# ScalarE's statistics of x at other steps, narrow products on quarters of the array, some statistics on VectorE

## The chip, the core and the metric

The kernel runs on one core of a Trainium2 chip. The metric is device time in microseconds, from the median of three runs. A core has five engines that each work through their own instruction list in order: TensorE (PE; its weight loads are shown apart as PEld), VectorE (DVE), ScalarE (ACT), GpSimd (POOL) and SyncE (SP, which only issues transfers here). They meet at semaphores.

## The reference, cut to what matters

```python
# x: 4096 tokens x 512 channels, float32
xn    = layernorm(x)                       # over the 512 channels of a token
dbl   = xn @ x_proj_w.T                    # 128 columns of rank, 16 of B, 16 of C
delta = softplus(dbl[:, :128] @ dt_proj_w.T + dt_proj_b)
h_t   = exp(delta_t * A) * h_(t-1) + (delta_t * xn_t) * B_t   # 512 channels x 16 states
x1    = x + (h_t . C_t) + xn * D
x2    = layernorm(x1)
logits = rms_scaled(x2) @ router_logits    # 8 experts, the two best are taken
out   = x1 + sum over the two experts of weight * ((gelu(x2 @ Wg) * (x2 @ Wu)) @ Wd)
```

## The kernel before

The tokens are cut into 8 **chunks** of 512 (CH); a chunk lies in SBUF as 4 blocks of 128 tokens (TB). A chunk has 64 **steps** (UNITS): 16 states times 4 blocks of 128 channels. At a step `st`, POOL multiplies `dbu` (L615), ACT computes the decay `exp(delta*A)` into a PSUM bank (`decay`, L811), DVE runs the scan over the 512 tokens (`scan`, L969), PE transposes the results of five steps ago (`transpose_h`, L1219), and DVE adds those of six steps ago, weighted with C, to x1 (`accumulate`, L985). There are only two banks for the decay (DAR), so ACT can be two steps ahead of the scan and no more, and a scan waits for its decay. In the first two chunks a half of the sums is formed by ACT and PE instead (`scale` L825, `add_up` L1229).

All engines run through the same loop over steps, and each has numbers that say at which step of a chunk its part of the other work stands. The **prologue** prepares the next chunk while this one is scanned: statistics of x (`stats_x`: a sum and a sum of squares for each block, by two ACT passes with an accumulator, `mean` L726 and `variance` L730), the inverse root on POOL (`inverse_root`, L573 to L578), the normalised `xn` (`norm_x`, L721), its transposition to `u`, and the products with `u`: rank (L1179), B and C together (`project_cb`, 32 columns, L1186), delta (L1208). ACT copies each result out of PSUM; B goes through DRAM (`store_b`, `spread_b`) to be spread over the partitions. The **epilogue** finishes the chunk before: statistics of x1 (`stats_x1`), `norm_x1` (L835), transposition (L1239), copies (L842), the logits (`logits`, 8 columns, L1248), then on DVE the routing, the places and the tables of tiles, then the scatter of the rows (L599).

The experts' work comes in 71 **tiles** of 128 routed rows. A tile is cut into pieces: 8 pieces of gate and up (L1286, 4 products of 128x128 each), one transposition of rows (L1271; from tile 45 on DVE does it, L1004) and 4 pieces of down (L1299). ACT applies gelu (L864, with an ACT table load before and after it, L860 and L866), DVE multiplies gate by up (`gate`, L1091), ACT weighs the result (L872) and POOL adds it to the output (L644). `room` says how many passes of PE a step is taken to have free, and a loop hands the pieces out to the steps by it, so that eight tiles go into each chunk from the third on; 28 tiles are left when the scans end. The last 22 tiles need the routing of the last chunk.

Where a bank of the ring of four is taken and given back, the code says `begin`, `ended`, `full` (wait until written) and `taken_away` (wait until read). These waits hold the whole engine.

Of the kernel before, what the change touches and what calls it, by code (L numbers as in the profile page):

```python
# [12 lines left out]
P = 128  # L13
# [5 lines left out]
def selective_scan_moe_kernel(nc, x, A_log, D, x_proj_T, dt_proj_T, dt_bias, router_logits,  # L19
# [34 lines left out]

    SQ = 32
# [3 lines left out]
    with ctx:  # L59
# [3 lines left out]
        def sem(name):  # L63
# [16 lines left out]
        wr = sb("wr", [P, KB, E])  # L80
        escale = sb("escale", [P, E])
        iota_e = sb("iota_e", [P, E])
        region_of = sb("region_of", [P, E])
        pad_rows = sb("pad_rows", [P, ROW])
        pid = sb("pid", [P, 1])
# [8 lines left out]
        cb = sb("cb", [2 * NS, CH])  # L94
# [3 lines left out]
        lgT = zabs[0:E, 0]  # L98
# [73 lines left out]
            "pads_placed added tag_ready mean_ready mean2_ready down_half rows_turned").split()}  # L172
# [21 lines left out]
        EPI_FIRST = dict(ac_st=3, sp_x1=33, gp_r=13, ac_n=10, gp_rms=14, gp_tag=15, pe_x2=11, ac_x2=12, pe_lgT=14,  # L194
# [5 lines left out]
        PE_RK, AC_RK, PE_CB, AC_CB, PE_CT, AC_CT, SP_B = 37, 41, 42, 46, 47, 48, 47  # L200
# [12 lines left out]
        PE_BASED, PE_BASE, AC_BASE = 2, 56, 57  # L213

# [23 lines left out]
        def room(s):  # L238
# [5 lines left out]
            passes -= 1 * (s - at["pe_x2"] in range(TB)) + 2 * (s - at["pe_lgT"] in range(KB)) + 1.5 * (s == at["pe_rank"])  # L244
            passes -= 1 * (s in range(PE_U, PE_U + 2 * KB, 2)) + 2 * (s - PE_RK in range(KB)) + 2 * (s - PE_CB in range(KB))
# [103 lines left out]
        def take_turn(st, until, *what):  # L349
# [7 lines left out]
                                                                     ("b", 0), ("z", 0, 2), ("z", 0, 3), ("ct", 0)]  # L357
        for i, what in enumerate(head):
            take_turn(i - 2 * UNITS, i - 2 * UNITS, *what)
        for st in range(STEPS):  # L360
# [15 lines left out]
            if c is not None:  # L376
# [5 lines left out]
                for what, first, last in (("rk", PE_RK, AC_RK), ("cb", PE_CB, AC_CB), ("ct", PE_CT, AC_CT)):  # L382
                    if s == first:
                        take_turn(st, st - s + last, what, c)
# [65 lines left out]
        def _(sp):  # L450
# [36 lines left out]
            def store_b(c):  # L487
                taken_away(sp, "cb", c)
                sp.dma_start(b_rows[c * NS:(c + 1) * NS, :], cb[NS:2 * NS, :]).then_inc(S["b_stored"], 16)
# [79 lines left out]
        def _(gp):  # L569
            def inverse_root(which, signal, mid, ready, shifted, count, root=DM ** 0.5):  # L570
# [83 lines left out]
            gp.memset(before[:], 1.0)  # L654
            gp.memset(pad_rows[:], 0.0)
# [22 lines left out]
            for st in range(STEPS):  # L678
# [3 lines left out]
                if c is not None:  # L682
                    if s == at["gp_r"]:
                        inverse_root(1, "var2_ready", "var2_eps_ready", "rstd2_ready", "stats2_ready", c + 1)
# [4 lines left out]
                    if s in range(at["gp_rows"], at["gp_rows"] + TB * TOP_K):  # L689
                        send_rows(c, s - at["gp_rows"])  # L690
                    if c == LAST and s == at["gp_rows"] + TB * TOP_K:
                        gp.wait_ge(S["pad_ready"], 1)
                        for e in range(E):
# [4 lines left out]
                if c is not None:  # L698
                    if s == GP_R:
                        inverse_root(0, "var_ready", "var_eps_ready", "rstd_ready", "stats_ready", c + 1)  # L700
# [12 lines left out]
        def _(ac):  # L713
# [14 lines left out]
            def variance(which, c, t, src, out, signal, ready):  # L728
                ac.wait_ge(S[signal], (c - (which == 0)) * TB + t + 1)
# [46 lines left out]
            def copy_cb(c):  # L776
                full(ac, "cb", c)
                wait(ac, "b_stored", c * 16)
                nc.scalar.copy(cb[:], ring_bank("cb", c)[0:2 * NS, :]).then_inc(free("cb", c), 1)
# [64 lines left out]
            def copy_lgT(c):  # L844
                full(ac, "lgT", c)
                ac.wait_ge(S["delta_ready"], min(c + 2, NC) * KB)
                nc.scalar.copy(lgT, ring_bank("lgT", c)[0:E, :]).then_inc(free("lgT", c), 1)
# [40 lines left out]
            nc.scalar.copy(brep[:, 0], ring_bank("b", 0)[:]).then_inc(free("b", 0), 1)  # L888
            softplus_1(0, 1)
# [8 lines left out]
            for ahead in range(STEPS + AC_AHEAD):  # L898
# [16 lines left out]
                if c is not None:  # L915
                    if s - at["ac_st"] in range(TB + 1):
# [7 lines left out]
                    if s == at["ac_ex"]:  # L924
                        exps(c)
                c, s = prologue(st)
# [472 lines left out]
```

## Time and profile before

| | |
|---|---|
| median of three runs | 1447.0 us (1445.88 to 1449.44) |
| the profiled execution | 1447.75 us, of which 1446.0 us is the span of the profile |
| granted TensorE clock, mean | 0.967 |
| busy share of the span: PE, DVE, ACT, POOL | 90%, 80%, 65%, 69% |
| first scan, last scan begin at | 33.6 us, 1104.6 us |
| the chain that ended last: PE, DVE, POOL, ACT, issue, DMA | 45%, 14%, 12%, 10%, 12%, 5% |

The busy shares are means over three stages. Up to 1106 us the scans run with everything else around them; from 1106 to about 1187 us the last chunk is finished and its rows scattered while PE works on the tiles that are left; from there to the end PE does one tile after the other. A row of the profile's timeline gives the start, the duration, the engine, line, operation and tile, and in brackets how long the engine had been idle before it and for whom it waited.

### The profile page before, as it was taken

The page shows a single profiled execution, that of the slowest core. Times are in us where ns is not written, and L with a number is a line of the kernel's source. Part 1 is how long each engine was busy: PE and PEld are TensorE (multiplying, and loading weights), DVE is VectorE, ACT ScalarE, POOL GpSimd, SP SyncE. Part 2 cuts the span into 40 slices and gives each one's busy share as a digit, 9 for nine tenths or more (in the row PEclk, how much of TensorE's full clock was granted, in tenths as well). Part 3 has the DMA queues.
Part 4 walks back from the last instruction along what each step waited for, and adds up shares of the span by engine and source line. Part 5 has one row for each costly group of instructions (what it writes and reads, how often), then busy time and mean ns, then how long its engine had stood idle before and what let it go on. Part 6 is the DMA issues. An engine that isn't in the chain of part 4 may idle for free.

```text
span 1446.0 us, 25849 instructions
## 1 busy us (share of the span) xinstructions
PE 1302.8 (90%) x8198; PEld 977.6 (68%) x8198; DVE 1162.6 (80%) x1841; ACT 933.5 (65%) x1589; POOL 993.8 (69%) x888
## 2 busy tenths in 40 slices
PE   5688689667999999999999999999979889999996
PEld 2345344435777778777777777678867667888875
DVE  2998898899999998999999999999998444545450
ACT  4778878755796679667967796779556333333332
POOL 4987979877987998799879987998681521111111
PEclk9799899888999999999999999999999989999999
DMA  3112130235796988698869787878896799999995
GB/s 113 45 37 66 45 111 31 84 117 207 231 290 204 313 246 285 214 316 244 282 223 316 243 277 232 301 227 271 294 301 204 265 356 341 355 343 348 343 356 136
DMA packets 153480, 333.05 MB, mean 230 GB/s; under 512 B 32448, under 2 KB 32960, under 8 KB 153344
## 3 DMA queue, kind: packets, MB, share of 16 engines
q1 hardware_dynamic: 137280, 293.31, 58.5%
q0 software_dynamic: 16064, 38.09, 11.4%
q8 instruction: 65, 1.06, 0.3%
q14 instruction: 71, 0.58, 0.1%
HBM read 284.36 MB, written 47.00 MB: 229 GB/s over the span
## 4 chain that ended last, share of the span: by engine, by line
PE 45%; DVE 14%; issue 12%; POOL 12%; ACT 10%; DMA 5%; SPq 2%; DVEq 0%; POOLq 0%; ACTq 0%
PE bank L1286 21%; PE bank L1299 10%; POOL dbu L615 9%; PE bank L1219 6%; DVE h L969 5%; DVE x L985 4%; DMA w_down<-expert_weights 3%; ACT bank L811 2%; PE bank L1248 2%; PE bank L1186 2%; PE bank L1179 1%; PE bank L1208 1%; ACT L860 1%; DMA delta<-expert_weights 1%; ACT rows L835 1%
## 5 line engine op out<-in xcount | busy, mean ns | idle before, releaser
L615 POOL TENSOR_TENSOR dbu<-du,brep 128x512 f32<-128x512 f32 x512 | 671.8, 1500 | 68.3 <-DVE h L969 51.0
L969 DVE TENSOR_TENSOR_SCAN h<-bank,state,dbu 128x512 f32<-128x512 f32 x512 | 648.1, 1275 | 44.1 <-ACT bank L811 43.7
L1286 PEld LDWEIGHTS bank<-xT,w_gu 128*128 128x128 f32 x4544 | 538.6, 193 | 70.1 <-issue 60.2
L1286 PE MATMUL bank<-xT,w_gu 128*128 128x128 f32 x4544 | 558.2, 277 | 15.5 <-ACT u L842 9.0
L811 ACT ACTIVATE bank<-delta,a_neg 128x512 f32<-128x512 f32 x512 | 350.0, 687 | 253.8 <-DVE h L969 252.4
L1219 PEld LDWEIGHTS bank<-ident,h 128*128 128x128 f32 x2048 | 246.5, 146 | 213.1 <-issue 79.1
L1219 PE MATMUL bank<-ident,h 128*128 128x128 f32 x2048 | 324.5, 284 | 72.9 <-DVE x L985 48.0
L985 DVE SCALAR_TENSOR_TENSOR x<-bank,ct,x 128x512 f32<-128x512 f32 x440 | 321.3, 730 | 19.6 <-PE bank L1219 18.1
L644 POOL DMA_INDIRECT out<-ysb,aux x71 | 112.3, 1582 | 251.4 <-ACT ysb L872 201.9
L1299 PE MATMUL bank<-w_down,act 128*128 128x512 f32 x432 | 208.4, 599 | 8.7 <-DMA w_down<-expert_weights 6.5
L1004 DVE STREAM_TRANSPOSE xT<-xt 32x128 f32<-32x128 f32 x416 | 125.8, 302 | 48.3 <-DMA xt<-sorted_rows 43.0
L872 ACT ACTIVATE ysb<-bank,aux 128x512 f32<-128x512 f32 x71 | 48.3, 681 | 154.1 <-PE bank L1299 136.9
L1091 DVE TENSOR_TENSOR act<-act,bank 128x512 f32<-128x512 f32 x71 | 48.6, 684 | 111.5 <-PE bank L1286 110.7
L1299 PEld LDWEIGHTS bank<-w_down,act 128*128 128x128 f32 x432 | 72.8, 191 | 58.8 <-issue 53.7
L866 ACT ACT_TABLE_LOAD x71 | 91.1, 1283 | 1.3
L860 ACT ACT_TABLE_LOAD x71 | 91.1, 1283 | 1.3
L599 POOL DMA_INDIRECT sorted_rows<-rows,slot x64 | 64.2, 1004 | 38.8 <-DVE slot L1048 28.6
L1229 PE MATMUL bank<-xt,ident 128*128 128x512 f32 x144 | 82.0, 654 | 0.0
L864 ACT ACTIVATE act<-bank 128x512 f32<-128x512 f32 x71 | 42.4, 598 | 47.5 <-PE bank L1286 47.0
L1299 PE MATMUL bank<-delta,act 128*128 128x512 f32 x136 | 62.4, 593 | 0.5 <-DMA delta<-expert_weights 0.5
L825 ACT ACTIVATE xt<-bank,ct 128x512 f32<-128x512 f32 x72 | 48.5, 674 | 8.1 <-PE bank L1219 8.0
L573 POOL TENSOR_SCALAR nmr<-mv 128x4 f32<-128x4 f32 x16 | 3.9, 243 | 60.2 <-ACT rows L730 39.6
(149 smaller groups left out, 1033.2 us busy)
## 6 DMA issues: line engine op xcount, KB each, us to landing
w_gu<-expert_weights SPq DMA_DIRECT2D x71, 2048.0 KB, 9.6
w_down<-expert_weights SPq DMA_DIRECT2D x108, 512.0 KB, 8.9
brep<-b_rows SPq DMA_DIRECT2D x127, 256.0 KB, 6.3
xt<-sorted_rows SPq DMA_DIRECT2D x71, 256.0 KB, 6.4
delta<-expert_weights SPq DMA_DIRECT2D x34, 512.0 KB, 9.0
x_in<-x SPq DMA_DIRECT2D x8, 1024.0 KB, 6.3
out<-x SPq DMA_DIRECT2D x8, 1024.0 KB, 12.5
aux<-sorted_rows SPq DMA_DIRECT2D x142, 0.5 KB, 5.8
```

Of the source, the lines that this page charges most:

```text
L615: gp.tensor_tensor(dbu[:, st % BR], du[:, c % 2, k], brep[:, m % BRR], ALU.mult).then_inc(S["dbu_ready"], 1)
L644: gp.indirect_dma_start(out=out, out_offset=bass.IndirectOffsetOnAxis(ap=aux[:, g % AUXR, 0:1].bitcast(I32), axis=0), in_=ysb[:, g % 2], i ...
L811: nc.scalar.activation(da[st % DAR][:], delta[:, c % 2, k], ACT.Exp, scale=a_neg[:, k, n:n + 1])\
L860: nc.scalar.preload_act_table_set("gelu_apprx_tanh_and_others")
L866: nc.scalar.preload_act_table_set("natural_log_exp_and_others")
L969: V.tensor_tensor_scan(h[:, m % HG, k], da[st % DAR][:], dbu[:, st % BR], state[:, n, k:k + 1], ALU.mult, ALU.add).then_inc(S["scan_done"], 1)
L985: V.scalar_tensor_tensor(x1[:, c % 2, t], hT[q % HTR][:], ct[:, c % 2, t, n:n + 1], x1[:, c % 2, t], ALU.mult, ALU.add).then_inc(S["acc_do ...
L1004: last = V.transpose(xT[j * SQ:(j + 1) * SQ, g % 2, :, i * SQ:(i + 1) * SQ], by_square[i * SQ:(i + 1) * SQ, j])
L1219: last = nc.tensor.transpose(hT[q % HTR][:, k * P:(k + 1) * P], h[:, m % HG, k, t * P:(t + 1) * P], ident[:])
L1229: last = nc.tensor.matmul(ring_bank("y", c, t)[:], ident[:], xt[:, t], start=n == 0, stop=n == states(c) - 1)
L1286: last = nc.tensor.matmul(ring_bank(what, g)[:, j * P:(j + 1) * P], w_gu[:, g % 2, k, half * H + j * P:half * H + (j + 1) * P], xT[:, g % ...
L1299: last = nc.tensor.matmul(ring_bank("o", g)[:], act[:, g % 2, k, :], down_w[b][:, k, :], start=k == 0, stop=k == KB - 1)
```

## The change

Six things are changed.

1. The statistics of x of chunks 4 to 7 start 15 steps earlier: at step 61 of the chunk two before (`AC_ST_SOON = -3`) in place of step 12 of the chunk before; POOL's inverse root goes from step 24 to 6, and `norm_x` from steps 22 and 23 (two blocks each) to 8 to 11 (one each).
2. The statistics of x of chunk 2, and those of x1 of chunk 0 and of the last chunk, are taken by DVE (`bn_stats`, `bn_aggr`) at the steps at which ACT took them.
3. `project_cb` and `logits` write the four products over 128 channels each to a quarter of the partitions of the bank (32 each), not accumulated, and are issued at one step (42 and 22, or 15 after chunk 1) in place of one product a step. The router's weights are padded with zeros to 32 columns.
4. The quarters are added by the next product: `transpose_c` and `transpose_logits` become products with `adder` (four 32x32 unit matrices above each other), and a new product `add_b` at step 44 sums B, which ACT copies (`copy_b`, step 45) to a corner of `pad_rows`, from where it is stored. `copy_cb` comes at step 43 in place of 46 and copies 128 partitions.
5. `room` counts two passes for the four products of a kind, and so the pieces of the tiles lie at other steps.
6. At the start, one more memset on POOL, one more reduction on DVE, and `project_cb(0)` in one go ahead of the first product for delta.

```diff
-        EPI = dict(ac_st=3, sp_x1=33, gp_r=14, ac_n=12, gp_rms=15, gp_tag=16, pe_x2=14, ac_x2=15, pe_lgT=19,
+        EPI = dict(ac_st=3, sp_x1=33, gp_r=14, ac_n=12, gp_rms=15, gp_tag=16, pe_x2=14, ac_x2=15, pe_lgT=22,
...
-        PE_RK, AC_RK, PE_CB, AC_CB, PE_CT, AC_CT, SP_B = 37, 41, 42, 46, 47, 48, 47
+        PE_RK, AC_RK, PE_CB, AC_CB, PE_BS, AC_BS, PE_CT, AC_CT, SP_B = 37, 41, 42, 43, 44, 45, 47, 48, 47
...
+        X1_BY_DV = (0, LAST)
+        SOON = range(PE_BASED + 2, NC)
+        AC_ST_SOON, GP_R_SOON, AC_XN_SOON = -3, 6, 8
+        X_STATS = {c: (c - 1) * UNITS + (AC_ST_SOON if c in SOON else AC_ST) for c in range(1, NC)}
...
-            passes -= 1 * (s - at["pe_x2"] in range(TB)) + 2 * (s - at["pe_lgT"] in range(KB)) + 1.5 * (s == at["pe_rank"])
-            passes -= 1 * (s in range(PE_U, PE_U + 2 * KB, 2)) + 2 * (s - PE_RK in range(KB)) + 2 * (s - PE_CB in range(KB))
+            passes -= 1 * (s - at["pe_x2"] in range(TB)) + 2 * (s == at["pe_lgT"]) + 1.5 * (s == at["pe_rank"])
+            passes -= 1 * (s in range(PE_U, PE_U + 2 * KB, 2)) + 2 * (s - PE_RK in range(KB)) + 2 * (s in (PE_CB, PE_BS))
...
             def copy_cb(c):
                 full(ac, "cb", c)
+                if c >= 1:
+                    full(ac, "ct", c - 1)
+                nc.scalar.copy(cb[:], ring_bank("cb", c)[:]).then_inc(free("cb", c), 1)
+
+            def copy_b(c):
+                full(ac, "bs", c)
...
                 wait(ac, "b_stored", c * 16)
-                nc.scalar.copy(cb[:], ring_bank("cb", c)[0:2 * NS, :]).then_inc(free("cb", c), 1)
+                nc.scalar.copy(b_row, ring_bank("bs", c)[0:NS, :]).then_inc(free("bs", c), 1)
...
-                    if s - at["ac_st"] in range(TB + 1):
+                    if s - at["ac_st"] in range(TB + 1) and c not in X1_BY_DV:
                         stats_x1(c, s - at["ac_st"])
...
+                for c in X_STATS:
+                    if st - X_STATS[c] in range(TB + 1) and c != 2:
+                        stats_x(c, st - X_STATS[c])
...
-                        if s == AC_XN + t // 2:
+                        if s == (AC_XN_SOON + t if c in SOON else AC_XN + t // 2):
                             norm_x(c, t)
...
+                    if c in X1_BY_DV and s in range(at["ac_st"] + 1, at["ac_st"] + 1 + TB):
+                        aggregate(1, s - at["ac_st"] - 1, "var2_ready")
...
+                        dv.wait_ge(S["acc_done"], adds((c + 1) * UNITS - TB + t + 1))
+                        stats(x1[:, c % 2, t], t)
...
-            def project_cb(c, k):
-                if k == 0:
-                    begin("cb", c)
-                last = nc.tensor.matmul(ring_bank("cb", c)[0:2 * NS, :], wcb[:, k, :], u[:, k, :], start=k == 0, stop=k == KB - 1)
-                if k == KB - 1:
-                    ended(last, "cb", c)
+            def project_cb(c):
+
+                to = begin("cb", c)
+                for k in range(KB):
+                    last = nc.tensor.matmul(to[k * Q:(k + 1) * Q, :], wcb[:, k, :], u[:, k, :], start=True, stop=True)
+                ended(last, "cb", c)
+
+            def add_b(c):
+                taken_away(pe, "cb", c)
+                to = begin("bs", c)
+                ended(nc.tensor.matmul(to[0:NS, :], adder[:, NS:2 * NS], cb[:], start=True, stop=True), "bs", c)
...
-                    last = nc.tensor.transpose(to[:, t * NS:(t + 1) * NS], cb[0:NS, t * P:(t + 1) * P], ident[0:NS, 0:NS])
+                    last = nc.tensor.matmul(to[:, t * NS:(t + 1) * NS], cb[:, t * P:(t + 1) * P], adder[:, 0:NS], start=True, stop=True)
...
+            def logits(c):
+
+                to = begin("lgT", c)
+                for t in range(TB):
+                    taken_away(pe, "x2", c, t)
+                for k in range(KB):
+                    last = nc.tensor.matmul(to[k * Q:(k + 1) * Q, :], wr_q[:, k, :], x2T[:, :, k, :], start=True, stop=True)
+                ended(last, "lgT", c)
```

ScalarE while chunk 6 begins to be scanned, before: the statistics of x (`xn,mv`, L726 and L730) of chunk 7 stand between the normalisations of x1 (`rows`, L835) and the copies of the transposed x2 (`u`, L842), steps 12 to 17; L811 is the decay.

```order
L835 ACTIVATE rows<-x,nmr,rstd 128x512 x2
L726 ACTIVATE xn,mv<-x_in 128x512
L811 ACTIVATE bank<-delta,a_neg 128x512
L857 COPY xT<-bank 128x512
L835 ACTIVATE rows<-x,nmr,rstd 128x512 x2
L726 ACTIVATE xn,mv<-x_in 128x512
L730 ACTIVATE xn,mv<-x_in,mv 128x512
L811 ACTIVATE bank<-delta,a_neg 128x512
L726 ACTIVATE xn,mv<-x_in 128x512
L730 ACTIVATE xn,mv<-x_in,mv 128x512
L811 ACTIVATE bank<-delta,a_neg 128x512
```

The same statistics now, steps 61 of chunk 5 to 1 of chunk 6 (the decay is L846, the passes L751 and L756), behind the gelu of step 59 (L899) and its table loads.

```order
L895 ACT_TABLE_LOAD
L899 ACTIVATE act<-bank 128x512
L901 ACT_TABLE_LOAD
L846 ACTIVATE bank<-delta,a_neg 128x512 x2
L751 ACTIVATE xn,mv<-x_in 128x512
L846 ACTIVATE bank<-delta,a_neg 128x512
L751 ACTIVATE xn,mv<-x_in 128x512
L756 ACTIVATE xn,mv<-x_in,mv 128x512
L846 ACTIVATE bank<-delta,a_neg 128x512
L864 COPY state<-h 128x4
L892 COPY xT<-bank 128x512
L751 ACTIVATE xn,mv<-x_in 128x512
```

They moved out of the crowded steps 12 to 17 to the end of the chunk before, where only the transposed rows' copy (L892) and a weighing stand between them and the statistics of x1 that follow at step 3.

TensorE in chunk 6 at steps 42 to 45, before: a product for B and C (L1186) at each step, between the transpositions of h (L1219), pieces of tiles (L1286, L1271, L1299) and the first product for delta (L1208).

```order
L1186 MATMUL bank<-u,wcb 32x512
L1219 MATMUL bank<-ident,h 128x128 x4
L1186 MATMUL bank<-u,wcb 32x512
L1286 MATMUL bank<-xT,w_gu 128x128 x4
L1219 MATMUL bank<-ident,h 128x128 x4
L1186 MATMUL bank<-u,wcb 32x512
L1208 MATMUL bank<-dr,wdt 128x512
L1219 MATMUL bank<-ident,h 128x128 x4
L1186 MATMUL bank<-u,wcb 32x512
L1271 MATMUL bank<-ident,xt 128x128 x4
```

The same steps now: the four products in one go (L1245), then `add_b` (L1251) two steps later, which waits for ACT's copy of `cb`.

```order
L1245 MATMUL bank<-u,wcb 32x512 x4
L1348 MATMUL bank<-xT,w_gu 128x128 x4
L1282 MATMUL bank<-ident,h 128x128 x4
L1348 MATMUL bank<-xT,w_gu 128x128 x4
L1333 MATMUL bank<-ident,xt 128x128 x4
L1282 MATMUL bank<-ident,h 128x128 x4
L1251 MATMUL bank<-cb,adder 16x512
L1271 MATMUL bank<-dr,wdt 128x512
```

Four products that stood at four steps now stand at one, pieces of tiles filled the steps that came free, and one product with a wait was added.

VectorE where the scans end, now: the statistics of the last x1 (L993, L997) between the last sums (L1024) and a tile's product of gate and up (L1130); before, none of these rows was there and ACT did them.

```order
L1024 SCALAR_TENSOR_TENSOR x<-bank,ct,x 128x512 x5
L993 BN_STATS st<-x 128x6
L1024 SCALAR_TENSOR_TENSOR x<-bank,ct,x 128x512
L997 BN_AGGR mv<-st 128x2
L993 BN_STATS st<-x 128x6
L1024 SCALAR_TENSOR_TENSOR x<-bank,ct,x 128x512
L997 BN_AGGR mv<-st 128x2
L993 BN_STATS st<-x 128x6
L1130 TENSOR_TENSOR act<-act,bank 128x512
L997 BN_AGGR mv<-st 128x2
```

The last of the four blocks' statistics now stands behind the tile's product L1130 on DVE.

## Rows read from the trace of the kernel before

**Rows 1.** Busy us by stretch, chunks 6 and 7: PE, PEld, DVE, ACT, POOL; clock; DMA.

```profile
825.47:968.90 143.43, 138.87 (x943) 108.97 (x944) 133.92 (x186) 108.49 (x190) 125.59 (x110) 1.00 0.80 258
968.90:1106.00 137.10, 129.26 (x906) 103.64 (x905) 132.22 (x186) 88.96 (x146) 101.42 (x87) 1.00 0.84 275
```

**Rows 2.** Waits of DVE in chunk 6: us in total, times, longest.

```profile
DVE h L969 <- ACT bank L811: 5.0, 8, 1.2
DVE act L1091 <- PE bank L1286: 1.9, 2, 1.0
DVE x L985 <- PE bank L1219: 1.3, 6, 0.2
```

**Rows 3.** Waits of PE in chunk 6.

```profile
PE bank L1299 <- DMA w_down<-expert_weights: 3.0, 2, 1.7
PE bank L1286 <- ACT u L842: 2.2, 1, 2.2
PE bank L1239 <- ACT u L842: 0.6, 1, 0.6
```

**Rows 4.** Timeline of DVE in chunk 6: scans that waited for their decay.

```profile
859.97 1.28 DVE L969 TENSOR_TENSOR_SCAN h<-bank,state,dbu 128x512 f32<-128x512 f32 x1 [0.98 <-ACT bank L811]
864.41 1.28 DVE L969 TENSOR_TENSOR_SCAN h<-bank,state,dbu 128x512 f32<-128x512 f32 x1 [0.58 <-ACT bank L811]
866.78 1.28 DVE L969 TENSOR_TENSOR_SCAN h<-bank,state,dbu 128x512 f32<-128x512 f32 x1 [0.45 <-ACT bank L811]
873.02 1.28 DVE L969 TENSOR_TENSOR_SCAN h<-bank,state,dbu 128x512 f32<-128x512 f32 x1 [0.65 <-ACT bank L811]
...
951.25 1.28 DVE L969 TENSOR_TENSOR_SCAN h<-bank,state,dbu 128x512 f32<-128x512 f32 x1 [1.22 <-ACT bank L811]
```

**Rows 5.** Busy us by stretch: steps 61 to 1, 3 to 7, 14 to 18 around 830 us.

```profile
819.38:829.78 10.40, 8.70 (x56) 6.52 (x55) 9.99 (x12) 7.35 (x11) 10.16 (x10) 1.00 0.98 330
...
831.97:843.14 11.17, 11.17 (x86) 9.63 (x85) 9.97 (x12) 9.76 (x20) 10.89 (x9) 1.00 0.88 265
...
855.19:866.74 11.55, 8.76 (x61) 6.78 (x60) 9.58 (x11) 11.55 (x29) 9.24 (x10) 1.00 0.89 281
```

**Rows 6.** Timeline of ACT: from one block's statistics to the next decay.

```profile
859.87 0.62 ACT L726 ACTIVATE xn<-x_in 128x512 f32<-128x512 f32 x1
...
861.19 0.67 ACT L811 ACTIVATE bank<-delta,a_neg 128x512 f32<-128x512 f32 x1
```

**Rows 7.** The chain that ended last: narrow products, the turn to the last tiles, one tile.

```profile
25.36 1.83 PE bank L1186 x4
...
1129.52 3.53 PE bank L1248 x8
...
1148.86 16.16 DMA delta<-expert_weights
...
1208.40 7.14 PE bank L1286 x64
1215.55 3.44 PE bank L1299 x8
```

**Rows 8.** Timeline of ACT, POOL and PE behind the last scan.

```profile
1114.82 0.63 ACT L726 ACTIVATE rows<-x 128x512 f32<-128x512 f32 x1
...
1120.78 0.24 POOL L573 TENSOR_SCALAR nmr<-mv 128x4 f32<-128x4 f32 x1 [22.79 <-ACT rows L730]
...
1123.63 3.38 PE L1239 MATMUL bank<-ident,rows 128*128 128x128 f32 x16 [3.30 <-ACT rows L835]
```

**Rows 9.** Timeline of DVE behind the last scan.

```profile
1117.36 0.69 DVE L1091 TENSOR_TENSOR act<-act,bank 128x512 f32<-128x512 f32 x1 [1.93 <-PE bank L1286]
...
1134.58 0.19 DVE L1011 TENSOR_TENSOR lg<-bank,rrms 128x32 f32<-128x32 f32 x1 [11.58 <-PE bank L1256]
```

**Rows 10.** Groups of instructions: busy us, mean ns of one, idle before.

```profile
L779 ACT COPY cb<-bank 32x512 f32<-32x512 f32 x8 | 4.5, 565 | 0.1
...
L954 DVE BATCH_NORM_STATS2 st<-x_in 128x6 f32<-128x512 f32 x4 | 2.5, 681 | 6.3 <-DMA x_in<-x 6.3
...
L958 DVE BATCH_NORM_AGGREGATE mv<-st 128x2 f32<-128x6 f32 x4 | 0.4, 159 | 0.0
```

**Rows 11.** Waits of DVE in chunk 1, 146 to 190 us.

```profile
DVE h L969 <- ACT bank L811: 6.4, 9, 2.5
```

**Rows 12.** Timeline of DVE late in chunk 0.

```profile
112.28 1.28 DVE L969 TENSOR_TENSOR_SCAN h<-bank,state,dbu 128x512 f32<-128x512 f32 x1 [2.69 <-ACT bank L811]
```

**Rows 13.** Timeline of ACT late in chunk 1.

```profile
226.80 0.69 ACT L825 ACTIVATE xt<-bank,ct 128x512 f32<-128x512 f32 x1 [1.99 <-PE bank L1219]
```

More of the change, by code:

```diff
@@ L80, in selective_scan_moe_kernel @@
         wr = sb("wr", [P, KB, E])
+        wr_q = sb("wr_q", [P, KB, Q])
+        adder = sb("adder", [P, Q])
         escale = sb("escale", [P, E])
@@ L381, in selective_scan_moe_kernel @@
                     take_turn(st, st + AC_BASE - PE_BASE, "base", c, s - PE_BASE)
-                for what, first, last in (("rk", PE_RK, AC_RK), ("cb", PE_CB, AC_CB), ("ct", PE_CT, AC_CT)):
+                for what, first, last in (("rk", PE_RK, AC_RK), ("cb", PE_CB, AC_CB), ("bs", PE_BS, AC_BS),
+                                          ("ct", PE_CT, AC_CT)):
                     if s == first:
@@ L569, in _, with inverse_root @@
         def _(gp):
-            def inverse_root(which, signal, mid, ready, shifted, count, root=DM ** 0.5):
+            def inverse_root(which, signal, mid, ready, shifted, count, root):
                 gp.wait_ge(S[signal], count * TB)
@@ L654, in _ @@
             gp.memset(before[:], 1.0)
+            gp.memset(wr_q[:], 0.0).then_inc(S["filled"], 1)
             gp.memset(pad_rows[:], 0.0)
@@ L728, in variance @@
             def variance(which, c, t, src, out, signal, ready):
-                ac.wait_ge(S[signal], (c - (which == 0)) * TB + t + 1)
+                before = c - 1 - (which == 0 and c > 2)
+                ac.wait_ge(S[signal], before * TB + t + 1)
                 nc.scalar.activation(out, src, ACT.Square, bias=mv[:, which, t, 0:1], scale=-float(DM) ** -0.5,
@@ L1240, in transpose_x2 @@
                 ended(last, "x2", c, t)
-            def logits(c, k):
-                if k == 0:
-                    begin("lgT", c)
-                    for t in range(TB):
-                        taken_away(pe, "x2", c, t)
-                last = nc.tensor.matmul(ring_bank("lgT", c)[0:E, :], wr[:, k, :], x2T[:, :, k, :], start=k == 0, stop=k == KB - 1)
-                if k == KB - 1:
-                    ended(last, "lgT", c)
+            def logits(c):
[5 more added lines that the diff above has]
+                ended(last, "lgT", c)
             def transpose_logits(c):
@@ L1255, in transpose_logits @@
                 for t in range(TB):
-                    last = nc.tensor.transpose(to[:, t * E:(t + 1) * E], lgT[:, t * P:(t + 1) * P], ident[0:E, 0:E])
+                    last = nc.tensor.matmul(to[:, t * E:(t + 1) * E], lgT[:, t * P:(t + 1) * P], adder[:, 0:E], start=True, stop=True)
                 ended(last, "lg", c)
@@ L1314, in _ @@
                 project_rank(0, k)
-            for k in range(KB):
-                project_cb(0, k)
-                if k == KB // 2 - 1:
-                    time_rank(0, 0)
+            pe.wait_ge(S["adder_ready"], 1)
+            project_cb(0)
+            time_rank(0, 0)
             time_rank(0, 1)
             spread_first()
+            add_b(0)
             time_rank(0, 2)
@@ L1334, in _ @@
                         transpose_x2(c, t)
-                    for k in parts(s, at["pe_lgT"], at["per"]):
-                        logits(c, k)
+                    if s == at["pe_lgT"]:
+                        logits(c)
                     if s == at["pe_lg"]:
```

76 lines of the change are left out of this document (53 added, 23 removed).

## The prediction

> **What bounds the kernel now.** I read the table of stretches first, cut at the scans, since shares over the whole span mix three stages. In chunk 6, which stands for chunks 3 to 6, of 143.43 us PE is busy for 138.87 and DVE for 133.92 [rows 1]: two engines are near full at once, ACT (108.49) and POOL (125.59) are not. So neither alone is the bound; what is to be read is who waits for whom. DVE loses 5.0 us to decays that ACT brings late and 3.2 us to PE (1.9 for a tile's gate and up, 1.3 for transposed h) [rows 2]. PE in turn loses 2.8 us to ACT's copies of x2 and 3.0 us to weights [rows 3], and nothing to DVE. The reader should see a ring: late ACT delays both, and PE's own work delays DVE. Then the timeline of DVE shows where: of the 5.0 us, 2.66 us (0.98, 0.58, 0.45, 0.65) fall between 859 and 873 us, and one more wait of 1.22 at 951 us [rows 4]. The first four lie where ACT is busy for 11.55 of 11.55 us [rows 5], which is where the statistics of x stand. Chunk 7, without a prologue, takes 137.10 us [rows 1].
>
> Behind the last scan the chain of waits is another: ACT's statistics of x1 from 1114.82, POOL's root from 1120.78, PE's transposition at 1123.63 after 3.30 us of idling [rows 8], the logits for 3.53 us [rows 7], the routing on DVE at 1134.58 [rows 9], then the transfers. After that the tiles run at 7.14 + 3.44 = 10.58 us each [rows 7], and what came earlier before them comes out at the end.
>
> **The change, part by part.** The sum is made against the profiled execution, 1447.75 us, which lies 0.75 us above the median.
>
> *Price of four products on quarters.* In the trace one product of 512 columns is two records; two products of 32 columns take 1.83 us, four of 8 columns 3.53 us, so a record takes 0.45 us and four products 3.6, much as at 128 columns (8 records in 3.44) [rows 7]. No row shows two products in different quarters side by side. From below: if all four run together, two records, 0.9 us. From above: nothing overlaps, 3.6 us. I take a middle: PE goes through its list in order, and the second record of a product needs the same columns as its first, so it can begin only when that is through; the next product's first record can go beside it. That makes five slots of eight, 2.25 us. The Trainium skill (TensorE: Matmul & The Clock Gate, Part 3, What overlaps and what doesn't) says that matmuls start and end in program order, which is this case; no run here shows it. Its section Measured speedup vs the span model gives 2.38 times for three products in three column groups; at that efficiency four would take about 1.15 us, an estimate from that page, and the sum would be near the first rival's. The skill also has a rule against the change (TensorEngine Tiling (Array Packing), Key Properties): a change of the tiling mode drains the engine; if a drain took as long as one record, which no row shows, two per group would take back 0.9 of the 1.35 us.
>
> *TensorE, per chunk.* Two groups fall from 3.6 to 2.25 us each, `add_b` costs one product, 0.9, and the eight small products with `adder` are two records in place of one, some 0.3: 1.5 us less (bounds 4.2 less, 1.2 more).
>
> *Statistics of x, chunks 4 to 7.* One block's pair of passes takes 1.32 us on ACT (859.87 to 861.19) [rows 6], 5.3 for four. Taken out of steps 12 to 17, the four waits of 2.66 us go, and with them PE's 2.8 for the copies behind them. They cost again where they land: at steps 61 to 1 ACT is busy for 7.35 of 10.40 us, so 3.05 are free for 5.3 [rows 5], 2.2 too little. A decay may lead by two steps, which hides about 1 us of that; but the statistics of x1 follow at once (9.76 of 11.17 busy [rows 5]), and four normalisations now stand at steps 8 to 11. I take 1.8 us returned, between 0.8 (the lead hides most) and 4 (nothing hidden, the normalisations too). The new order of pieces puts a gelu one step earlier, onto a softplus: the wait at 951 us grows, 0.4. DVE's 3.2 us of waiting for PE: PE has 1.5 + 2.8 us less to do or wait for, and I let 1.5 of the 3.2 go. Sum per chunk: -2.66 + 1.8 + 0.4 - 1.5 = -2.0, four times -8.0. POOL's root, which moves from step 24 to 6, follows the statistics by the same few steps and POOL has 18 us free in a chunk [rows 1], which hides it; were that cover gone, scans would wait for `dbu` behind it, which the bound of 4 takes in.
>
> *The end.* DVE's statistics of the last block stand behind the product at 1117.36 (0.69) [rows 9], and take 0.62 + 0.16 [rows 10]: 1118.9, where POOL began at 1120.78. 1.8 us earlier, and PE's 3.30 of idling shrink by it. Logits 1.3 less, their small products 0.2 more: -2.9. Scatter, weights and tiles follow those two chains and move with them; the 16.16 us for which PE's next weights were under way [rows 7] are those of transfers that begin with the scatter.
>
> *Chunks 0 and 1.* Late in each, one scan waits 2.69 us [rows 12]; in chunk 1 ACT just then waits 1.99 for PE [rows 13], which is at the rank and B/C products. 3.6 us become 2.25 + 0.9: 0.5 each, -1.0. In chunk 1 the statistics of chunk 0's x1 and chunk 2's x move to DVE: eight blocks at 0.62 + 0.10 are 5.8 us more on DVE, against 6.4 us in which it waited for ACT there [rows 11], most of them behind these passes: 0 (from -0.6 to +2).
>
> *The start.* Four B/C products in place of two ahead of the first delta: 2.25 - 1.83 = 0.4; ACT's extra copy of 0.57 [rows 10]; a memset: +1.0. Chunk 2 pays at its end for chunk 4's statistics and wins on its logits, chunk 7 has only the moved pieces: 0.
>
> Sum: -8.0 - 2.9 - 1.0 + 0 + 1.0 = -10.9, so 1436.9 for a run like the profiled one and **1436 us** beside the median.
>
> **The rivals.**
> *All four quarters together* (0.9 us). For it: nothing in the program keeps the products apart, and they write different partitions. Against it: the order of the records. PE saves 4.2 us a chunk and 2.5 of DVE's 3.2 go: -3.0 four times; the end -4.2, chunks 0 and 1 -2.6, the start 0, chunk 2 -1. Sum -19.8: **1427 us**.
> *No overlap* (3.6 us). For it: a record takes as long at 8 and 32 columns as at 128 [rows 7], so width alone buys nothing, and the change doesn't do what it says. PE then has 1.2 us more per chunk and DVE's waits for it stay: -0.5 four times; the end -1.6, chunks 0 and 1 +1.8, the start +2.5: +0.7, **1448 us**.
> *ScalarE gives it back.* The bursts of gelu, statistics of x and of x1 from step 59 to 13 join; 4 us return per chunk in place of 1.8, the rest as forecast: about -2, **1445 us**. For it: 9.76 of 11.17 us are taken already [rows 5].
> *Slower: ACT held at `copy_cb`.* It now stands one step behind the whole burst. If four products take 3.6 us, ACT waits some 2.5 us there with the decay queued behind it, of which its lead hides 1: 1.4 for each of seven chunks, +10, on top of the case without overlap: **1458 us**. It decides from a burst of about 2.3 us on. Against it: the old order had a product at the step ahead of the copy as well, and ACT idled 0.1 us ahead of all eight copies together [rows 10].
>
> **How the numbers follow.** The forecast 0.42 (its own range 1431 to 1441: 0.8 or 4 us returned, PE's waits all or none), all together 0.28, no overlap 0.12, given back 0.10, slower 0.08. 0.3%, about what a measurement here can tell from no change, is 4.3 us: the first two are faster by more, no overlap and given back count as the same, the last as slower: 0.70, 0.22, 0.08. The range takes in the second case with the bound below it and the two near 1446: 1424 to 1446.
>
> **What would show it.** Four records of `wcb` and of `wr_q` starting side by side or not: from first start to last end 0.9, 2.25 or 3.6 us. The waits of DVE for the decay at steps 15 to 22 gone, new ones at steps 62 to 2 and 13 to 16; PE's waits for L842 gone. The period of chunks 3 to 6 at 141.4 (forecast), 140.4 (together), near 143 (rivals). POOL's last root 1.8 us nearer to the last scan. The prediction is wrong if DVE waits elsewhere for as long as before, if PE stands at `add_b` for the copy of `cb`, or if the last tiles wait for weights whose transfers don't come earlier with the routing.

## The result and the profile after

The changed kernel takes 1424.59 us, median of 4 runs (1423.51 to 1426.87), beside 1446.44 us for the kernel before (4 runs, 1444.98 to 1449.44): 0.9848 of it, 95% interval 0.9828 to 0.9869. That is 21.9 us less; 10.9 less was forecast, 1436 us with a range of 1424 to 1446. The profiled execution took 1425.42 us with a span of 1423.7. The table below says where the difference of the two spans, 22.3 us, lies. Each chunk is taken from its first scan to the first scan of the next, in us, from the starts of the scans in the two traces.

| stretch | before | after | difference | forecast |
|---|---|---|---|---|
| up to the first scan | 33.6 | 33.8 | +0.1 | +1.0 |
| chunk 0 | 106.4 | 105.3 | -1.1 | -0.5 |
| chunk 1 | 117.5 | 114.5 | -3.0 | -0.5 |
| chunk 2 | 137.4 | 139.1 | +1.7 | 0 |
| chunks 3 to 6 | 143.3, 144.0, 143.3, 143.4 | 140.0, 140.1, 140.1, 140.1 | -13.7 | -8.0 |
| chunk 7 | 137.0 | 136.0 | -1.0 | 0 |
| behind the last scan | 340.1 | 334.8 | -5.3 | -2.9 |

First the price on which the most hung. The groups of TensorE's instructions, with shapes kept apart, show for the changed kernel the four narrow products of each group (64 records are 8 groups of 8); the columns are count, busy us, mean ns of one, idle us ahead. ScalarE's copy behind them is from the groups of ACT:

```profile
L1311 PE MATMUL bank<-u,wr_q 128*32 128x512 f32 x64 | 8.5, 605 | 0.0
L1245 PE MATMUL bank<-u,wcb 128*32 128x512 f32 x64 | 8.5, 605 | 0.0
...
L1251 PE MATMUL bank<-cb,adder 128*16 128x512 f32 x16 | 8.3, 598 | 0.0
```

```profile
L806 ACT COPY cb<-bank 128x512 f32<-128x512 f32 x8 | 4.7, 583 | 0.0
```

A group of eight records takes 8.5 / 8 = 1.06 us, where four products of 8 columns took 3.53 before [rows 7]. A record lasts as long as ever (605 ns; 604 and 594 for the same products before), so four lie on top of each other, twice. The idle column is 0.0: neither a product nor the copy behind it waits.

The stretches of chunks 6 and 7 answer to [rows 1] (PE, PEld, DVE, ACT, POOL busy, then the granted clock, the DMA share, GB/s):

```profile
812.80:952.86 140.06, 135.44 (x952) 108.57 (x952) 133.06 (x187) 107.62 (x185) 125.75 (x110) 1.00 0.82 264
952.86:1088.86 136.00, 126.40 (x902) 102.61 (x902) 131.98 (x186) 88.59 (x145) 101.39 (x87) 1.00 0.85 274
```

The waits of DVE and then of PE in chunk 6 (us in total, times, longest) answer to [rows 2, 3]:

```profile
DVE h L1008 <- ACT bank L846: 5.2, 6, 1.9
DVE x L1024 <- PE bank L1282: 0.5, 2, 0.3
```

```profile
PE bank L1282 <- DVE x L1024: 1.7, 4, 0.5
PE bank L1333 <- ACT act L899: 1.2, 1, 1.2
PE bank L1302 <- ACT rows L870: 1.0, 1, 1.0
PE bank L1221 <- ACT u L788: 0.5, 1, 0.5
```

The reader should see three things. DVE's waits for PE are nearly gone, 3.2 to 0.5 us. Its waits for the decays are not, 5.0 to 5.2. And PE now waits for DVE (1.7), which it did not before: PE is no longer the late one. Chunk 6 is 3.37 us shorter, and what is left of that beside the waits is DVE's busy time, 133.92 to 133.06, though it has one instruction more. Where DVE need not wait, an instruction starts some 0.08 us before the one ahead of it ends (one scan runs from 926.84 to 928.11, the next instruction starts at 928.03); a wait loses this overlap besides. There were 16 waits and are 8, and 0.86 over 8 is some 0.1 us each.

Where the decays come late has changed. DVE's timeline of chunk 6, four of the six scans that wait (the number in brackets is the idle time ahead), answers to [rows 4]:

```profile
824.97 1.28 DVE L1008 TENSOR_TENSOR_SCAN h<-bank,state,dbu 128x512 f32<-128x512 f32 x1 [1.09 <-ACT bank L846]
...
841.94 1.28 DVE L1008 TENSOR_TENSOR_SCAN h<-bank,state,dbu 128x512 f32<-128x512 f32 x1 [0.83 <-ACT bank L846]
...
932.74 1.28 DVE L1008 TENSOR_TENSOR_SCAN h<-bank,state,dbu 128x512 f32<-128x512 f32 x1 [1.92 <-ACT bank L846]
...
948.59 1.28 DVE L1008 TENSOR_TENSOR_SCAN h<-bank,state,dbu 128x512 f32<-128x512 f32 x1 [0.48 <-ACT bank L846]
```

These are the scans at steps 6, 14, 54 and 62; the two that are not shown, at steps 34 and 43, wait 0.48 and 0.37 us, much as two did before (0.47 and 0.28). ACT's timeline ahead of the longest shows a gelu between its two table loads, and a softplus right behind it, all ahead of the next decay at 932.02:

```profile
927.14 1.28 ACT L895 ACT_TABLE_LOAD   x1
928.43 0.60 ACT L899 ACTIVATE act<-bank 128x512 f32<-128x512 f32 x1
929.05 1.28 ACT L901 ACT_TABLE_LOAD   x1
930.34 0.69 ACT L829 ACTIVATE zabs<-bank,bdt 128x512 f32<-128x512 f32 x1
930.93 0.68 ACT L831 ACTIVATE delta<-bank,bdt 128x512 f32<-128x512 f32 x1
931.50 0.63 ACT L834 ACTIVATE zabs<-zabs 128x512 f32<-128x512 f32 x1
932.02 0.69 ACT L846 ACTIVATE bank<-delta,a_neg 128x512 f32<-128x512 f32 x1
```

Behind the last scan (it ends at 1088.86, before at 1105.92) the chain of waits answers to [rows 7 to 9]:

```profile
1102.31 1.05 POOL rstd L594
1103.69 0.69 issue
1104.39 2.22 ACT rows L870 x3
...
1109.06 1.00 PE bank L1311 x8
1110.06 1.09 PE bank L1348 x8
1111.14 0.81 PE bank L1318 x8
1112.87 0.56 DVE ix L1058 x5
```

Counted from the end of the last scan, the first of the x2 transpositions starts at 15.7 us (17.7 before) and the first scatter at 27.8 (33.3 before): 5.5 us earlier. The end comes 5.3 us earlier. The statistics by DVE stand at 1094.43 to 1101.57, between products of C, as forecast.

One more line was not forecast. The windows over the x2 transpositions, the kernel before and then the changed one, show the granted clock (the third number from the right):

```profile
1123.63:1128.46 4.83, 4.72 (x18) 3.28 (x19) 0.00 (x0) 4.01 (x7) 2.73 (x3) 0.65 1.02 337
```

```profile
1104.53:1108.01 3.48, 3.33 (x19) 2.14 (x20) 1.91 (x7) 3.48 (x7) 3.20 (x4) 1.00 0.71 207
```

Before, TensorE had idled for 3.30 us [rows 8] and then spent most of the stretch at 1.2 GHz, a mean of 0.65. Now it idles 1.56 and keeps 2.4 GHz. The same products take 3.48 us in place of 4.83: 1.35 us.

### The profile page after: what moved, and what is told of

The parts are those of the page before. It is cut to its first block and busy times, and to the rows that moved or that the text cites. A ratio compares the mean times of both kernels' runs of the same rounds, so it can differ in the third digit from the quotient of the medians.

```text
span 1423.7 us, 26014 instructions
## 1 busy us (share of the span) xinstructions
PE 1272.0 (89%) x8278; PEld 974.3 (68%) x8278; DVE 1163.8 (82%) x1866; ACT 924.6 (65%) x1549; POOL 997.0 (70%) x890
## 5 line engine op out<-in xcount | busy, mean ns | idle before, releaser
L846 ACT ACTIVATE bank<-delta,a_neg 128x512 f32<-128x512 f32 x512 | 350.8, 687 | 240.7 <-DVE h L1008 238.5
L1024 DVE SCALAR_TENSOR_TENSOR x<-bank,ct,x 128x512 f32<-128x512 f32 x440 | 320.2, 728 | 11.4 <-PE bank L1282 10.7
L1130 DVE TENSOR_TENSOR act<-act,bank 128x512 f32<-128x512 f32 x71 | 48.4, 681 | 143.3 <-PE bank L1348 143.3
L899 ACT ACTIVATE act<-bank 128x512 f32<-128x512 f32 x71 | 42.4, 597 | 48.8 <-PE bank L1348 48.3
L637 POOL TENSOR_TENSOR delta<-delta,zabs 128x512 f32<-128x512 f32 x28 | 39.8, 1423 | 3.0 <-ACT zabs L838 3.0
## 6 DMA issues: line engine op xcount, KB each, us to landing
delta<-expert_weights SPq DMA_DIRECT2D x34, 512.0 KB, 10.9
```

Of the source, the lines that this page charges most:

```text
L846: nc.scalar.activation(da[st % DAR][:], delta[:, c % 2, k], ACT.Exp, scale=a_neg[:, k, n:n + 1])\
L1024: V.scalar_tensor_tensor(x1[:, c % 2, t], hT[q % HTR][:], ct[:, c % 2, t, n:n + 1], x1[:, c % 2, t], ALU.mult, ALU.add).then_inc(S["acc_do ...
```

## The experiments

Two theories stood after this. *A*: the products on quarters are nearly the whole gain, and the moved statistics give back what they take (5.0 against 5.2 us of waiting for decays). *B*: the statistics are what the steady chunks gain. Lengths of the chunks by run, as above, from the one profiled execution of each kernel, with the median and the ratio to the kernel before measured beside it:

| kernel | us | ratio (95%) | chunk 1 | chunk 2 | chunks 3 to 6 | behind the last scan |
|---|---|---|---|---|---|---|
| quarters only | 1440.29 | 0.9947 (0.9932 to 0.9963) | 115.2 | 139.4 | 142.8, 142.9, 144.4, 142.8 | 336.7 |
| statistics only | 1435.82 | 0.9924 (0.9898 to 0.9950) | 116.4 | 138.2 | 141.6, 141.9, 141.6, 141.7 | 335.2 |
| old steps of x | 1438.94 | 0.9941 (0.9922 to 0.9960) | 114.4 | 139.0 | 144.4, 142.8, 142.8, 144.4 | 333.9 |
| one quarter | 1454.61 | 1.0051 (1.0034 to 1.0068) | 118.7 | 140.9 | 144.2 (all four) | 335.3 |
| two quarters | 1432.79 | 0.9906 (0.9889 to 0.9923) | 115.3 | 140.1 | 141.1 (all four) | 333.8 |
| old pieces | 1421.91 | 0.9828 (0.9811 to 0.9845) | 114.4 | 138.5 | 140.0 (all four) | 334.7 |
| norm later | 1420.37 | 0.9822 (0.9804 to 0.9839) | 114.4 | 139.3 | 139.1 (all four) | 333.2 |
| both orders | 1417.04 | 0.9801 (0.9783 to 0.9819) | 114.4 | 138.3 | 138.5, 138.5, 138.5, 138.7 | 333.3 |
| softplus earlier | 1421.69 | 0.9818 (0.9784 to 0.9851) | 117.0 | 138.0 | 139.0, 138.9, 138.8, 138.8 | 333.5 |
| and gates later | 1429.10 | 0.9863 (0.9833 to 0.9893) | 117.0 | 139.4 | 141.3, 141.0, 139.7, 139.8 | 332.8 |

**The products on quarters alone.** All statistics are ScalarE's again, at their old steps (the root's factor, the counts of blocks and VectorE's two blocks of statistics go back with them).

```diff
-        X1_BY_DV = (0, LAST)
+        X1_BY_DV = ()
-        SOON = range(PE_BASED + 2, NC)
+        SOON = range(0)
```

> The products on quarters alone; all statistics stay with ScalarE at their old steps. Theory A (the four products run side by side, and TensorE's 2 x 2.5 us per chunk are nearly the whole gain): the chunks between scans 3 to 6 fall from 143.4 to 140 to 141 us, the time behind the last scan from 340.1 to about 338 (logits 2.5 us shorter, small products 0.5 longer, statistics as late as before), chunks 0 and 1 together 1 to 2 us shorter: 1428 to 1431 us. Theory B (the moved statistics are what the steady chunks gain, the products only help at the end): those chunks stay above 142, 1438 us or more.

It took 1440.29 us. Theory A falls: chunks 3 to 6 gain 0.3 us on average (one of them loses 1.1), and they and the total lie where B put them.

**The statistics alone.** The kernel before with the other half of the diff: `X1_BY_DV`, `SOON` and `X_STATS`, VectorE's statistics, the moved normalisation.

```diff
+        X1_BY_DV = (0, LAST)
+        SOON = range(PE_BASED + 2, NC)
+        AC_ST_SOON, GP_R_SOON, AC_XN_SOON = -3, 6, 8
```

> The kernel before with the statistics at their new steps and on VectorE, the products as they were. Theory A: the chunks 3 to 6 stay within 0.7 us of 143.4, since the decays come late elsewhere by as much; the time behind the last scan falls by 2 to 3.5 us; chunk 1 by 1 to 2: 1440 to 1443 us. Theory B: chunks 3 to 6 fall to 141 to 142, 1432 to 1437 us.

It took 1435.82 us; the steady chunks fell by 1.7 to 2.0, inside B's range. So alone the statistics give 12.5 us and the quarters 8.0, by the medians beside them. Chunks 3 to 6 lose 7.2 us in the one and 1.0 in the other, but 13.7 with both: more than the sum. Over the whole time the two nearly add up all the same, 20.5 against 21.9 us, since behind the last scan they gain 4.9 and 3.4 us alone and 5.3 together.

**The old steps of x in the changed kernel.**

```diff
-        SOON = range(PE_BASED + 2, NC)
+        SOON = range(0)
```

> The changed kernel with ScalarE's statistics and normalisation of x for chunks 4 to 7 back at their old steps; the products on quarters and VectorE's statistics stay. Theory A: within 2 us of the changed kernel, chunks 3 to 6 at 139.5 to 141, the wait for the decay back at steps 13 to 22 and gone at steps 5, 12 and 61; chunk 2, which got 1.7 us longer, is back at about 137.5: 1423 to 1427 us. Theory B: chunks 3 to 6 at 142 or more, 1431 us or more.

It took 1438.94 us, B's number. It also clears chunk 4's statistics of the longer chunk 2, which stays at 139.0 without them.

Why more than the sum? The waits of DVE in chunk 6 of the kernel with quarters only:

```profile
DVE h L1008 <- ACT bank L846: 7.5, 9, 1.9
DVE x L1024 <- PE bank L1282: 0.5, 2, 0.3
DVE act L1130 <- PE bank L1348: 0.5, 1, 0.5
```

The waits for PE fell by 2.2 us, those for ACT rose by 2.5. Steps 12 to 20 of chunk 6, in five kernels, tell why (the columns are those of the stretches above: start and end, length, then PE, PEld, DVE, ACT, POOL busy, then the clock). In order: before, quarters only, statistics only, changed, both orders (below).

```profile
850.51:870.45 19.94, 17.15 (x122) 13.62 (x122) 17.56 (x20) 19.88 (x42) 16.74 (x18) 1.00 0.85 267
```

```profile
847.01:867.65 20.64, 17.83 (x117) 14.09 (x116) 17.46 (x20) 20.25 (x42) 17.17 (x18) 0.92 0.86 277
```

```profile
844.65:863.63 18.98, 18.29 (x129) 14.17 (x129) 17.20 (x21) 17.31 (x29) 18.53 (x17) 1.00 0.87 270
```

```profile
836.76:855.17 18.41, 17.37 (x129) 14.28 (x128) 17.38 (x21) 16.27 (x27) 18.04 (x16) 1.00 0.95 298
```

```profile
830.78:848.33 17.55, 17.40 (x134) 15.12 (x133) 17.19 (x20) 15.27 (x26) 16.96 (x17) 1.00 0.86 261
```

With the statistics of x in it, ACT is busy for 19.88 of 19.94 us: this stretch lasts about as long as ACT's list, however much less PE has to do. With the quarters alone it even grows by 0.7 us: PE waits 2.1 us for ACT's copies there, and its clock falls to a mean of 0.92 (in chunks 3 and 4 of the kernel before it is 0.92 as well, and the stretch takes 20.45 and 20.51). With the statistics out, ACT has room and PE's savings count: 18.98 with the statistics alone, 18.41 with both, 2.2 us below the kernel with quarters only. That is most of what the two kernels differ by in the chunk (140.1 and 142.8).

Added up over chunks 3 to 6, these steps take 80.84 us before, 83.68 with the quarters alone (2.8 more), 75.97 with the statistics alone (4.9 less) and 73.59 with both (7.3 less). So 5.2 of the some 5.5 us by which both together gain more than the sum lie here. One thing stays open: the kernel with quarters only also has the pieces of the tiles at their new steps, and no run has the quarters with old pieces and old statistics, so what the order of the pieces takes from the quarters there isn't parted from what ACT's list takes.

**The same columns for all four.** The changed kernel with every instruction in its place, but the four products accumulate in quarter 0 (the copies and the small products take 32 partitions).

```diff
-    last = nc.tensor.matmul(to[k * Q:(k + 1) * Q, :], wcb[:, k, :], u[:, k, :], start=True, stop=True)
+    last = nc.tensor.matmul(to[0:Q, :], wcb[:, k, :], u[:, k, :], start=k == 0, stop=k == KB - 1)
```

> The changed kernel, every instruction at its step, but the four narrow products accumulate in one and the same quarter, so that they can't run side by side. Theory A: eight records take 3.5 us again, TensorE has 4.9 us more per chunk, which come back in the chunks 3 to 6 as 2.5 to 4 us each, at the end as 2.5: 1437 to 1446 us. Theory B: the chunks 3 to 6 grow by less than 1.5 us, 1427 to 1433 us.

The same edit is made in the logits. It took 1454.61 us, above theory A's range and slower than the kernel before by 0.3 to 0.7%. The groups of TensorE:

```profile
L1245 PE MATMUL bank<-u,wcb 128*32 128x512 f32 x64 | 29.0, 595 | 0.0
L1311 PE MATMUL bank<-u,wr_q 128*32 128x512 f32 x64 | 29.0, 595 | 0.0
```

29.0 / 8 = 3.6 us a group. Running side by side is thus worth 29 us by the two ratios (1.0051 and 0.9848), and without it the whole change is a loss: with the statistics already moved, 5.1 us more for PE make a steady chunk 4.2 us longer.

**Two quarters, two orders.** Two products accumulate in each of two quarters, in the order 0, 1, 0, 1 for B/C and 0, 0, 1, 1 for the logits.

```diff
+    last = nc.tensor.matmul(to[k % 2 * Q:(k % 2 + 1) * Q, :], wcb[:, k, :], u[:, k, :], start=k < 2, stop=k >= 2)
...
+    last = nc.tensor.matmul(to[k // 2 * Q:(k // 2 + 1) * Q, :], wr_q[:, k, :], x2T[:, :, k, :], start=k % 2 == 0, stop=k % 2 == 1)
```

> The changed kernel with its four narrow products on two quarters in place of four, so that two products accumulate in each: the B/C products take the quarters in the order 0, 1, 0, 1, the logits in the order 0, 0, 1, 1. Theory C (a record waits only for its own columns, whatever stands ahead of it in the list): both groups are four records deep, 4 x 0.43 + 0.17 = 1.9 us from the first start to the last end; the time lies a third of the way from the changed kernel to the one with one quarter, 1434 us. Theory D (records start in program order, the prediction's step): five slots for 0, 1, 0, 1, 2.3 us, and seven for 0, 0, 1, 1, 3.2 us; 1439 to 1448 us.

```profile
L1311 PE MATMUL bank<-u,wr_q 128*32 128x512 f32 x64 | 15.3, 598 | 0.0
L1245 PE MATMUL bank<-u,wcb 128*32 128x512 f32 x64 | 15.3, 598 | 0.0
```

15.3 / 8 = 1.91 us a group in both orders, and 1432.79 us: theory C. In the order 0, 0, 1, 1 a product for quarter 1 stands behind four records for quarter 0 and yet, by the length of the group, runs beside them: in the order of the list it would have taken theory D's 3.2 us. The Trainium skill (TensorE: Matmul & The Clock Gate, Part 3, What overlaps and what doesn't) says that matmuls start and end in program order; the trace of this run disagrees for products on different quarters.

**The pieces at their old steps.** `room` subtracts the passes at the four steps each at which the products stood before.

```diff
-    2 * (s == at["pe_lgT"])  ...  2 * (s in (PE_CB, PE_BS))
+    2 * (s - 19 in range(KB))  ...  2 * (s - PE_CB in range(KB))
```

> The changed kernel with the expert tiles' pieces at the steps that they had before (the gelus of a steady chunk at steps 3, 10, 19, 28, 31, 39, 52, 60 again); the products on quarters and the statistics stay as changed. Theory E (the new order of the pieces puts gelus where they make the decays later, as the kernel with the quarters alone showed: 7.5 us of waiting for decays in chunk 6 against 5.0; and TensorE has time enough): waits for decays 3 to 4 us in place of 5.2, chunks 3 to 6 at 138 to 139.2, 1415 to 1421 us. Theory F (the pieces had to move with the work, else gate and up are late again): 1.9 us of waits for gate and up come back, chunks 3 to 6 at 140 to 141.5, 1424 to 1430 us.

Neither theory: the steady chunks stay at 140.0, the time is 1421.91 us (0.9828 beside 0.9848, with intervals that overlap). The waits of DVE in chunk 6 show an exchange, gate and up late again at one place, and the decay near step 14 later (1.82 in place of 0.83):

```profile
DVE h L1008 <- ACT bank L846: 5.0, 6, 1.8
DVE act L1130 <- PE bank L1348: 1.0, 1, 1.0
```

Chunk 2 gets back 0.6 of its 1.7 us: the pieces' order is a part of that, not all.

**The normalisations of x later.**

```diff
-        AC_ST_SOON, GP_R_SOON, AC_XN_SOON = -3, 6, 8
+        AC_ST_SOON, GP_R_SOON, AC_XN_SOON = -3, 6, 22
```

> The changed kernel with the normalisations of x for chunks 4 to 7 at steps 22 to 25 in place of 8 to 11, where they stand beside a gelu and ahead of the normalisations of x1. If they are what is left of the price of the moved statistics, the wait of 0.83 us at step 14 goes and nothing comes in its place: chunks 3 to 6 at 139.2 to 139.5, 1421 us. If the gelu at step 11 alone makes the decay late, nothing changes: 140.1, 1424 to 1425 us; if the later steps are as full (copies of logits, gelu at step 27), up to 140.8.

1420.37 us, and chunks 3 to 6 at 139.1, about 1.0 us less each. The ratio, 0.9822, has an interval that overlaps with the changed kernel's; the gain is read from the chunks. DVE's waits for decays in chunk 6:

```profile
DVE h L1008 <- ACT bank L846: 4.3, 5, 1.9
```

The wait at step 14 is gone and nothing came in its place; the other five stand at the steps at which they stood. The four normalisations at steps 8 to 11 were what was left of the price of the moved statistics.

**Both orders.** The last two edits together.

> The two edits together: the pieces at their steps of before and the normalisations of x at steps 22 to 25. Theory E: the sum of both gains, chunks 3 to 6 at 137.5 to 138.6, 1412 to 1419 us. Theory F: 139.5 to 141, 1421 to 1428 us.

```profile
DVE h L1008 <- ACT bank L846: 3.1, 5, 1.5
DVE act L1130 <- PE bank L1348: 1.0, 1, 1.0
DVE x L1024 <- PE bank L1282: 0.4, 2, 0.2
```

1417.04 us, in theory E's range, chunks 3 to 6 at its upper end. The old pieces pay once the normalisations are out of the way: of the wait of 1.82 near step 14, 0.36 is left. This version is faster than both kernels, than the kernel before by 2.0% (1.8 to 2.2). It was not run on the same chip as the changed kernel; the two ratios, 0.9801 and 0.9848, have intervals that don't meet.

**Softplus one step earlier** (`PE_Z`, `AC_Z` 43, 44 in place of 44, 45, on the kernel with both orders).

> The kernel with both orders (pieces of before, normalisations of x at steps 22 to 25) with the four softplus passes one step earlier, so that the gelu at step 52 stands alone in its step of ScalarE's list. If a gelu makes the decays late only by what stands beside it (the prediction's term of a gelu on a softplus), the wait of 1.5 us at step 54 of the chunks 2 to 6 falls to 0.3 to 0.5: chunks 3 to 6 at 137.3 to 137.8, 1409 to 1413 us. If the two table loads and the gelu alone set it, nothing changes: 138.5, 1417 us.

Neither of the two: 1421.69 us, a ratio of 0.9818 whose interval takes in that of both orders, 0.9801. The wait behind the gelu at step 52 fell from 1.54 to 1.07 only, waits of 0.49 (for a decay) and 0.59 (for gate and up) came elsewhere in the chunk, and chunk 1 got 2.5 us longer:

```profile
DVE h L1008 <- ACT bank L846: 3.2, 6, 1.1
DVE act L1130 <- PE bank L1348: 1.6, 2, 1.0
```

**And the gates one step later** (`gelu_step[g] + 3`, `ROWS_T` piece + 2).

> As the one above, and VectorE's product of gelu and up one step later for every tile. If TensorE brings gate and up at a fixed time, the wait of 1.03 us for them at step 5 goes and with it some 0.1 us of overlap, the down products have two steps left and don't wait: chunks 3 to 6 another 0.9 to 1.2 shorter, 1404 to 1409 us. If the product is then late for the down pieces, TensorE waits and it comes back as waits for transposed h: no shorter, 1409 to 1414 us.

Neither again, 1429.10 us. The wait of 1.03 us for gate and up is gone, but PE now waits for ScalarE's gelu. PE's longest wait in chunk 6:

```profile
PE bank L1221 <- ACT act L899: 3.2, 1, 3.2
```

## Why the prediction was off

**The step that failed** is the price of four products on quarters: "PE goes through its list in order, and the second record of a product needs the same columns as its first", hence five slots of eight and 2.25 us. Measured are 1.06 us, two slots; the bound from below (0.9) and with it the first rival was the case. The two-quarters run shows what is wrong in the reason: a record does wait for its own columns, but not for records of other columns that stand ahead of it. What 2.25 us would have made of the time can be estimated from the runs: by their ratios, of 1447 us, groups two records deep (two on each quarter, one behind the other, as in the changed kernel) are 22.0 us below the kernel before, four deep 13.6 below, eight deep 7.4 above; on the line between the last two, five deep is some 8 below (an estimate; each of the three is known to some 3 us). As far as it goes, the wrong price accounts for the whole miss: the sum built on it, 10.9, was near what that price gives. For a steady chunk the same line gives 141.9 us, 1.6 less than before, where 2.0 was forecast.

That the rest of the sum comes out so near is in part luck. In chunk 6 of the two-quarters kernel, whose price is nearest to the forecast one, DVE waits 0.2 us longer for decays where 0.5 less was forecast, 1.9 less for PE (1.5 forecast), and 0.7 of lost overlap goes, which was not in the sum: 2.3 less in all (2.0 forecast). The rival with the right price said 1427, 2.4 us above the median. No drain shows between the tilings either: the idle time ahead of the groups is 0.0.

**PE per chunk** came out at 3.4 us less in chunk 6 (138.87 to 135.44), between the rival's 4.2 and the forecast's 1.5.

**The steady chunks.** The forecast for DVE's waits for decays was -2.66 + 1.8 + 0.4, 0.5 us less, and for those for PE 1.5 less: -2.0. Measured in chunk 6 are 0.2 more for decays, 2.7 less for PE and 0.9 less of lost overlap, which was not in the sum: -3.4. The first term was sized too small: it counted four waits, while the stretch around them lasted as long as ACT's list, so that it held up PE's savings too. Undone alone, the move costs 2.8 to 4.3 us per chunk. One of the four waits was also put down to the wrong cause: with the statistics moved and the pieces at their old steps, 0.48 or 0.49 of the 0.65 us at step 22 is left (statistics only, old pieces, both orders). What was returned was in the right place only in part: nothing at steps 62 to 2 (the 0.48 at 62 stands in the kernel with quarters only too), 0.83 at step 14 by the normalisations. The new order of the pieces cost more than 0.4: with quarters and the old statistics DVE waits 2.5 us longer for decays, 1.09 at step 6 and 1.92 in place of 1.22 at the softplus among it.

**The end.** Forecast were -1.8 for the statistics, -1.3 for the logits and +0.2. The statistics alone bring the first scatter forward by 3.1 us (30.2 behind the last scan in place of 33.3): 1.75 by the earlier transposition, the rest by the clock that no longer falls. The kernel with quarters only idles for 3.30 us there too and takes 3.2 for the x2 products; every kernel with VectorE's statistics at the end idles at most 1.56 and takes 2.8. The quarters add 2.4 (statistics only 30.2, changed 27.8): 2.5 for the logits, less 0.2 for what stands around them. How much of this reaches the end is less sure. From the first scatter to the end the changed kernel took 307.0 us and the kernel with the normalisations later, which has the same instructions there, 305.4; all twelve lie between 304.7 and 307.0. So the 5.3 us by which the end comes earlier are known to some 1.5.

**Chunks 0 and 1, chunk 2.** In chunk 1 the quarters give 2.3 us alone and the statistics 1.1, 3.0 together. DVE's waits for decays in it fall from 10.5 to 3.5, and its busy time grows by 4.4 (104.39 to 108.77): the forecast had set the two nearly equal. Chunk 2 was forecast at 0 with chunk 4's statistics as the cost; those cost nothing there. The quarters alone make it 2.0 us longer, the statistics alone 0.8, both 1.7. Of that, 0.6 is the order of the pieces; the rest is open.

**The other rivals.** No overlap: refuted by the 1.06 us, and the one-quarter run gives its time, 1454.6 rather than 1448. ScalarE gives it back: the decays' waits are indeed no less, but between steps 59 and 13, where this rival put them, 1.09 us at step 6 and 0.48 at 62 stand in the kernel with quarters only as well, where no statistics had moved; only the 0.83 at step 14, just behind, comes from the move. ACT held at `copy_cb`: the idle time ahead of its eight copies is 0.0.

## What to carry to other kernels

Where two engines are both near full, cut the steady period into short stretches and look for one in which an engine is busy from end to end: a saving on another engine counts only once that stretch has room, and two edits that take 1.0 and 7.2 us from such chunks alone may take 13.7 together. Four narrow products that each fill one quarter of the columns cost about as much as one (1.06 us, and 1.04 for `add_b` by itself). It pays where a product that is needed anyway can add their partial results, as for C and the logits; B needed one more. An engine's idle time on the last chain can cost more than itself: here 3.30 us, and 1.35 in the stretch behind it, at the lower clock.

## What the runs showed of the hardware

Four fp32 products of 512 columns on four quarters take 1.06 us as eight records, on two quarters 1.91, on one 3.6: depth per quarter times 0.43 us, plus what the last record takes beyond that, 0.17. The order of the products in the list plays no part (1.91 us for 0, 1, 0, 1 and for 0, 0, 1, 1). A wait cost VectorE about 0.1 us more than its idle time, by the busy time of chunk 6 with 16 and with 8 waits. TensorE idling for 3.30 us ahead of the last x2 transpositions was followed by a stretch at a mean clock of 0.65 (0.68 in the kernel with quarters only, which idled as long), idling for 1.56 us by one at 1.00.
